# Local attention: v as the stationary operand, probabilities divided before they are turned, four blocks in flight

## The edit

In the product with v, v becomes the stationary operand (64 columns of weights) and the turned probabilities move (128 columns). The two heads of a pair go to the two halves of the partitions of ps_ov, so that the result already has the layout that the output projection takes: the turn of the output, its buffer wa_on and the wait for it go. The division by the row sums moves ahead of the turn: VectorE multiplies the probabilities of the first four heads by the reciprocals, GpSimd those of the last four. The masked scores are written to the probabilities' buffer, which now exists twice (sm goes), and the exponential is taken in place. The order of each engine is written anew as one turn over blocks at several offsets, with up to four blocks in flight; the loop holds four blocks, and the first and last turns are written out. Functions not shown keep their operations and change only in how they are told their block, their guards and their waits.

```diff
+VRING = 4
+
+
+class At:
+
+    def __init__(self, b, known, half):
+        self.b, self.half = b, half
+        self.par, self.ring = known % 2, known % VRING
+
+    def from_block(self, n):
+        return not isinstance(self.b, int) or self.b >= n
+
+
+def block_turns(eng, turn, lowest, highest):
+
+    FIRST = VRING
+    end = (NB - highest) // VRING * VRING
+
+    def fixed(t):
+        turn(lambda off: At(t + off, t + off, (t + off) // 2) if 0 <= t + off < NB else None)
+
+    for t in range(-highest, FIRST):
+        fixed(t)
+    with eng.Fori(FIRST // VRING, end // VRING) as i:
+        for c in range(VRING):
+            turn(lambda off: At(i * VRING + (c + off), c + off, i * (VRING // 2) + (c + off) // 2))
+    for t in range(end, NB - lowest):
+        fixed(t)
+
+
...
         kT = sb("kT", [P, PAIRS, 2, P])
-        vv = sb("vv", [P, VRING * INNER])
-        sm = sb("sm", [P, 2, HG, 2 * P])
-        mn = sb("mn", [P, 2, HG])
-        pr = sb("pr", [P, 2, HG, 2 * P])
-        den = sb("den", [P, 2, FH])
-        rden = sb("rden", [P, FH])
+        vv = sb("vv", [P, VRING, INNER])
+        pr = sb("pr", [P, 2, 2, HG, 2 * P])
+        mn = sb("mn", [P, 2, 2, HG])
+        den = sb("den", [P, 2, 2, HG])
+        rden = sb("rden", [P, 2, 2, HG])
         pT = sb("pT", [P, 2, HG, 2, P])
-        on = sb("on", [P, FH, FD])
         oT = sb("oTb", [P, PAIRS, P])
...
         @block.gpsimd
         def _(pool):
...
+            def normalize_probs(x):
+                if x:
+                    pool.wait_ge(s["inverted"], x.b * 2 + 2 + ONE)
+                    nc.gpsimd.tensor_tensor(pr[:, x.par, 1], pr[:, x.par, 1], bcast(rden[:, x.par, 1], 2, 2 * P), ALU.mult)\
+                      .then_inc(s["p_normed1"], 1)
+
+            def turn(at):
+                rotate(at(0), 0, s["rot_q"])
+                stage_h(at(1))
+                scale_tables(at(1))
+                rotate(at(0), 1, s["rot_k"])
+                normalize_probs(at(-1))
...
         @block.tensor
         def _(pe):
...
-            def values(b, par, g):
-                pe.wait_ge(s["p_kept"], b * 2 + (g + 1) + ONE)
-                if g == 0:
-                    pe.wait_ge(s["f1_ready"], b + ONE)
-                    pe.wait_ge(s["v_kept"], b + 1 + ONE)
-                at = [((b + (VRING if slot == par else VRING - 1)) % VRING) * INNER for slot in range(2)]
-                for xx in range(PAIRS // 2):
-                    for r in range(2):
-                        h = 2 * (g * (PAIRS // 2) + xx) + r
...
+            def turn_probs(x, g, qk):
+                if x:
+                    pe.wait_ge(s[f"p_normed{g}"], x.b + 1 + ONE)
+                    if g == 1:
+                        pe.wait_ge(s["p_kept"], x.b * 2 + 1 + ONE)
+                    elif qk:
+                        pe.wait_ge(s["q_kept"], qk.b + 1 + ONE)
+                        pe.wait_ge(s["k_kept"], qk.b + 1 + ONE)
+                    else:
+                        pe.wait_ge(s["p_kept"], x.b * 2 + ONE)
+                    for hh in range(HG):
                         for slot in range(2):
-                            mm = nc.tensor.matmul(ps_o[:, h // 2, (h % 2) * FD:(h % 2 + 1) * FD], pT[:, g, r * 2 + xx, slot, :],
-                                                  vv[:, ds(at[slot] + h * FD, FD)], start=(slot == 0), stop=(slot == 1))
-                mm.then_inc(s["valued"], 1)
-
-            def turn_out(b):
-                pe.wait_ge(s["on_ready"], b + 1 + ONE)
-                for x in range(PAIRS):
-                    mm = nc.tensor.transpose(ps_o[:, x, :], on[:, 2 * x:2 * x + 2, :].rearrange("p h d -> p (h d)"), c.ident[:])
-                mm.then_inc(s["o_turned"], 1)
-
...
-                if not is_last(b):
-                    turn_qk(ahead[0])
-                if not is_first(b):
-                    project_out(b - 1)
+                            mm = nc.tensor.transpose(ps_t[:, hh // 2, ((hh % 2) * 2 + slot) * P:((hh % 2) * 2 + slot + 1) * P],
+                                                     pr[:, x.par, g, hh, slot * P:(slot + 1) * P], c.ident[:])
+                    mm.then_inc(s["p_turned"], 1)
+
+            def values(x, g):
+                if x:
+                    pe.wait_ge(s["p_kept"], x.b * 2 + (g + 1) + ONE)
+                    if g == 0:
+                        pe.wait_ge(s["v_kept"], x.b + 1 + ONE)
+                        if x.from_block(1):
+                            pe.wait_ge(s["f1_ready"], x.b + ONE)
+                    before = (x.ring - 1) % VRING
+                    for xx in range(PAIRS // 2):
+                        y = g * (PAIRS // 2) + xx
+                        for slot in range(2):
+                            for r in range(2):
+                                mm = nc.tensor.matmul(ps_o[FD * r:FD * r + FD, y, :], vv[:, x.ring if slot == x.par else before, (2 * y + r) * FD:(2 * y + r + 1) * FD],
+                                                      pT[:, g, r * 2 + xx, slot, :], start=(slot == 0), stop=(slot == 1))
+                    mm.then_inc(s["valued"], 1)
+
...
+            def turn(at):
+                project(at(1), 0)
+                project(at(1), 1)
+                turn_qk(at(0))
+                values(at(-2), 0)
+                values(at(-2), 1)
+                scores(at(0), 0)
+                turn_probs(at(-1), 0, at(0))
+                project(at(1), 2)
+                scores(at(0), 1)
+                project_out(at(-2))
+                turn_probs(at(-1), 1, None)
...
         @block.scalar
         def _(act):
...
+            def softmax(x, g):
+                if x:
+                    act.wait_ge(s["maxed"], x.b * 2 + (g + 1) + ONE)
+                    for hh in range(HG):
+                        nc.scalar.activation(pr[:, x.par, g, hh, :], pr[:, x.par, g, hh, :], ACT.Exp, bias=mn[:, x.par, g, hh:hh + 1],
+                                             scale=-1.0, accum_out=den[:, x.par, g, hh:hh + 1]).then_inc(s["exped"], 1)
+
...
+            def turn(at):
+                square(at(0))
+                keep_probs(at(-2), 0)
+                keep_v(at(0))
+                softmax(at(-1), 0)
+                norms(at(0))
+                keep_probs(at(-2), 1)
+                softmax(at(-1), 1)
+                keep_q(at(0))
+                keep_out(at(-2))
...
         @block.vector
         def _(dve):
...
-            def scale_out(b):
-                dve.wait_ge(s["valued"], b * 2 + 2 + ONE)
-                dve.wait_ge(s["recip"], b + 1 + ONE)
-                dve.wait_ge(s["o_turned"], b + ONE)
-                nc.vector.tensor_tensor(on[:], ps_o[:].rearrange("p x (r d) -> p (x r) d", d=FD), bcast(rden[:], 2, FD), ALU.mult)\
-                  .then_inc(s["on_ready"], 1)
-
...
+            def mask_scores(x, g):
+                if x:
+                    dve.wait_ge(s["scored"], x.b * 2 + (g + 1) + ONE)
+                    if x.from_block(2):
+                        dve.wait_ge(s["p_turned"], x.b * 2 - 3 + g + ONE)
+                    mask = masks[:, 1 + x.par if x.from_block(1) else 0, :]
+                    nc.vector.tensor_tensor(pr[:, x.par, g].rearrange("p (r x) n -> p r x n", r=2), ps_s[:].rearrange("p r (x n) -> p r x n", x=2),
+                                            bcast(bcast(mask, 1, 2), 1, 2), ALU.add).then_inc(s["masked"], 1)
...
+            def invert(x, g):
+                if x:
+                    dve.wait_ge(s["exped"], x.b * FH + HG * (g + 1) + ONE)
+                    nc.vector.reciprocal(rden[:, x.par, g], den[:, x.par, g]).then_inc(s["inverted"], 1)
+
+            def normalize_probs(x):
+                if x:
+                    dve.wait_ge(s["inverted"], x.b * 2 + 1 + ONE)
+                    nc.vector.tensor_tensor(pr[:, x.par, 0], pr[:, x.par, 0], bcast(rden[:, x.par, 0], 2, 2 * P), ALU.mult)\
+                      .then_inc(s["p_normed0"], 1)
...
+            def turn(at):
+                tables(at(0), 0)
+                keep_k(at(-1))
+                normalize_probs(at(-2))
+                invert(at(-2), 1)
+                tables(at(0), 1)
+                mask_scores(at(-1), 0)
+                minimum(at(-1), 0)
+                sums(at(0))
+                mask_scores(at(-1), 1)
+                clip(at(0))
+                minimum(at(-1), 1)
+                normalize(at(0))
+                invert(at(-1), 0)
+                residual(at(-3))
```

More of the change, by code:

```diff
@@ L62 @@
     "rinv v_kept sind rot_q rot_k normed qk_turned q_kept k_kept scored masked maxed exped "
[L63 removed]
+    "inverted p_normed0 p_normed1 p_turned p_kept valued o_kept outp f1_ready").split()
 MLP = ("w_loaded staged0 staged1 mean_done cen_ready sq_ready var_done ln_done rstd_ready norm_done h_ready "
@@ L1155, in window_attention @@
         block = t.enter_context(nc.Block())
[L1157 to L1168, removed]
         @block.sync
@@ L1188, in _ @@
         def _(pool):
[L1189 to L1211, removed]
+            def stage_h(x):
```

(191 more changed lines are left out.)

144 lines of the change are left out of this document (55 added, 89 removed).

## The program it belongs to

```python
h = shift_token(x)
q, k, v = jnp.split(h @ wqkv, 3, axis=-1)          # 8 heads of 64
q = l2norm(q) * qs
k = l2norm(k) * ksc
q, k = rotary_xpos(q, k)
# 32 blocks of 128 tokens; keys: the block and the one before
sim = jnp.einsum('bhwid,bhwjd->bhwij', bq, bk)
sim = jnp.where(mask, -jnp.finfo(sim.dtype).max, sim)
attn = jax.nn.softmax(sim, axis=-1)
out = jnp.einsum('bhwij,bhwjd->bhwid', attn, bv)
x = x + o @ wo
```

## The kernel as it stood

| | |
|---|---|
| time, median of 3 runs | 4727.31 us (4722.9 to 4728.77) |
| profiled execution, its own time | 4726.38 us |
| its span | 4724.5 us |
| TensorE matmul busy (PE) | 4495.7 us, 95% |
| weight loads (PEld) | 2199.5 us, 47% |
| VectorE (DVE) | 3808.3 us, 81% |
| ScalarE (ACT) | 3420.4 us, 72% |
| GpSimd (POOL) | 3109.0 us, 66% |

### Its profile

One profiled execution on the slowest core, in us unless ns is written; L12 is line 12 of the kernel. 1 busy time (PEld: TensorE's weight loads), 2 busy tenths in 40 slices (PEclk: granted clock), 3 DMA queues, 4 the chain that ended last, 5 costly groups with the idle time before them and its releaser, 6 DMA issues. The chain is left out here.

```text
span 4724.5 us, 146715 instructions
## 1 busy us (share of the span) xinstructions
PE 4495.7 (95%) x49556; PEld 2199.5 (47%) x49556; DVE 3808.3 (81%) x5640; ACT 3420.4 (72%) x4607; POOL 3109.0 (66%) x2078
## 2 busy tenths in 40 slices
PE   8899999999999999999999997699998989999899
PEld 5344444444444444444444442277774436777543
DVE  6799999999999999999999997566663336666433
ACT  6799999999999999999999995255553225555322
POOL 5899999999999999999999995222221012222110
PEclk9899999999999999999999998899999999999999
DMA  5400100100000011011000002300000000000000
GB/s 174 154 18 26 30 25 19 30 28 16 30 28 19 26 29 27 17 30 29 15 30 28 22 24 85 108 4 4 4 3 19 0 24 4 4 4 4 0 14 22
DMA packets 136783, 139.10 MB, mean 29 GB/s; under 512 B 43353, under 2 KB 103937, under 8 KB 136705
## 3 DMA queue, kind: packets, MB, share of 16 engines
q1 hardware_dynamic: 136704, 138.27, 9.6%
HBM read 92.05 MB, written 46.14 MB: 29 GB/s over the span
## 5 line engine op out<-in xcount | busy, mean ns | idle before, releaser
L763 POOL TENSOR_TENSOR y<-y 128x1024 f32<-128x1024 f32 x1408 | 2618.7, 1893 | 65.4 <-ACT y L858 65.0
L894 DVE TENSOR_TENSOR wt<-ps_n,y 128x512 f32<-128x512 f32 x4096 | 2608.0, 686 | 37.3 <-PE ps_n L781 17.7
L858 ACT ACTIVATE y<-ps_d 128x1024 f32<-128x1024 f32 x2048 | 1990.2, 1032 | 178.9 <-PE ps_d L781 100.4
L781 PE MATMUL ps_n<-qr,kr 96*32 96x512 bf16 x16384 | 1424.5, 380 | 0.0
L781 PE MATMUL ps_d<-qf,kf 96*32 96x512 bf16 x16416 | 1245.3, 379 | 13.4 <-PEq L136 13.4
L801 PE MATMUL ps_o<-wt,v_pair 128*32 128x512 f32 x8200 | 1065.1, 595 | 7.0 <-DVE wt L894 0.5
L781 PEld LDWEIGHTS ps_n<-qr,kr 96*32 96x32 bf16 x16384 | 433.2, 95 | 817.5 <-DVE wt L894 591.8
L781 PEld LDWEIGHTS ps_d<-qf,kf 96*32 96x32 bf16 x16416 | 436.4, 96 | 602.8 <-issue 257.5
L866 ACT ACTIVATE y<-y 128x1024 f32<-128x1024 f32 x640 | 681.4, 1065 | 0.0
L1380 ACT ACTIVATE wa_pr<-wa_sm,wa_mn 128x256 f32<-128x256 f32 x512 | 254.2, 497 | 324.6 <-DVE wa_mn L1463 324.6
L1207 POOL TENSOR_TENSOR wa_u<-wa_u,wa_vs 128x256 f32<-128x256 f32 x64 | 46.8, 731 | 660.9 <-DVE wa_vs L1431 660.9
(11 more groups left out here) (160 smaller groups left out, 3958.2 us busy)
## 6 DMA issues: line engine op xcount, KB each, us to landing
qk_parts<-p SPq DMA_DIRECT2D x48, 512.0 KB, 3.9
value_groups<-osb SPq DMA_DIRECT2D x512, 32.0 KB, 1.6
og<-value_groups SPq DMA_DIRECT2D x32, 512.0 KB, 7.1
kf<-qk_parts SPq DMA_DIRECT2D x64, 96.0 KB
kr<-qk_parts SPq DMA_DIRECT2D x64, 96.0 KB
qf<-qk_parts SPq DMA_DIRECT2D x128, 48.0 KB
qr<-qk_parts SPq DMA_DIRECT2D x128, 48.0 KB
xn<-in_L_attn_x SPq DMA_DIRECT2D x8, 512.0 KB, 5.1
```

Source lines behind the costliest of these rows:

```text
L763: nc.gpsimd.tensor_tensor(y[:, r], y[:, r], y[:, r], ALU.mult).then_inc(sq_pool, 1)
L781: mm = nc.tensor.matmul(out[COLS * g:COLS * (g + 1)], stationary[:, at + COLS * g:at + COLS * (g + 1)], moving, start=True, stop=True)
L858: nc.scalar.activation(y[:, u % YRING], ps_d[:, u % 2], ACT.Abs_reciprocal_sqrt).then_inc(rsqrt_done, 1)
L894: nc.vector.tensor_tensor(wt[:, tile % WRING, :], ps_n[:, tile % NRING, :], y[:, u % YRING, tile % 2, :], ALU.mult).then_inc(w_ready, 1)
```

## On the chip

The edit saved 4.6% of the run time.

The changed kernel takes 4510.7 us (median of 4 runs, 4508.52 to 4511.88) against 4728.04 us before, measured beside it: a ratio of 0.9541, 95% interval 0.9526 to 0.9556.

The account below looks back on a forecast made before the run. The prediction took TensorE to bound the two local-attention stages: 64 x about 2.2 us saved a block = 140 us, less some 10 us for longer fill and drain, gives 4597 us, range 4540 to 4655.

Parts of the forecast that it names:

- TensorE bounds the stage, every microsecond counts 64 times: Two local-attention stages: TensorE, busy 192.39 of 200 us, sets the time; each microsecond saved counts over 32 blocks, 2 layers.
- The product with v goes from 3.8 us to between 1.9 and 2.9, as the two halves overlap: Values products on TensorE: 0.06 to 0.09 us per instruction, 1.9 to 2.9 us a block instead of 3.8.
- The old product was limited by loading 128 columns of weights: Old values products: 0.119 us for 64 moving columns against 0.14 for 256 in the scores, so loading limits, not streaming.
- Column groups overlap in the first attention, 0.130 us against 0.595: First attention: products in four column groups of 32 take 0.130 us busy time per instruction against 0.595 for one.
- The turn of the output is worth 0.66 us: Local attention, TensorE: removing the turn of the output takes away 0.66 us a block.
- The period falls from 16.8 us to 14.2 to 15.2: Local attention, one block: period of 16.8 us by VectorE's instruction count; afterwards TensorE sets 14.2 to 15.2 us.
- Fill and drain cost some 10 us more: Ends of the two local-attention stages: longer fill and drain take some 10 us off the gain.
- VectorE rises from 11.7 to about 12.5 us a block and stays behind TensorE: VectorE, local attention: larger scaling and a small reciprocal add about 0.7 us on 11.7 a block; VectorE close behind TensorE.
- The way to the other side: Local attention: halves don't overlap, normalisation makes TensorE wait 2 us more a block than saved; some 4790 us; slower 0.05.

## Afterwards

### Why the prediction was wrong

The kernel became faster, as forecast, and for the reason forecast, but by 217 us where 131 were predicted (4597 us, range 4540 to 4655; measured 4510.7).

The main cause of the gain: in local attention TensorE sets the time, and it lost 3.02 of its 16.95 us a block. In what follows, the slot of a step is the time from its start to the start of the next step on TensorE, the period is the time from one block to the next, and the new form is the product with v stationary in two column halves, with the division ahead of the turn of the probabilities and no turn of the output. Of the 3.02 us, 1.56 are the product with v, where two heads now stream at the same time in two column halves, and 1.30 the turn of the output with the wait behind it. With the old roles in the product put back, alone, the changed kernel took 4611.9 us, 101 us more, and its period grew by 1.6 us, 64 times. With the 16 instructions of each half kept apart by other work it took 4631.0 us, no better than with the old roles.

The order is what makes this gain possible. Four kernels, timed against kernels before of 4727 and 4728 us, form a table:

| | old order | new order, four blocks in flight |
|---|---|---|
| old form | 4727.3 us | 4643.7 us |
| new form | 4789.5 us | 4510.7 us |

The new form alone made the kernel 62 us slower in the old order. TensorE then waited 1.14 us a block for GpSimd's division of the probabilities and 1.59 us for the norms behind it, which made the period 17.5 us, and in about one block of four its granted clock fell behind these waits to the lower of its levels of 1.2 and 2.4 GHz for some 3.4 us, which took another 1.6 us. Under the new order the same form is worth 133 us. The new order alone, with the old form, gave 84 us and a period of 15.94, so it is not the larger part by itself, but it hides both the division and the waits that TensorE had.

Point by point:

- *TensorE bounds the stage, every microsecond counts 64 times.* Right: it was busy 192 of 200 us and is now busy 200 of 200, and a period 1.6 us longer cost 101 us.
- *The product with v goes from 3.8 us to between 1.9 and 2.9, as the two halves overlap.* The mechanism is right, shown by the kernel with the halves kept apart. It ends at 1.90 us, the best of the range, but starts from 3.46 us and not from 3.8: the prediction took the busy time of a row for its slot. The two differences nearly cancel, so that the saving of 1.56 us lies inside the forecast 0.9 to 1.9 partly by luck.
- *The old product was limited by loading 128 columns of weights.* This was argued from the scores, 0.14 us for 256 moving columns, and that comparison does not hold: in the trace two score instructions start 7 ns apart every 0.216 us, so that 0.14 is not the time of one. Better evidence stands beside it: instructions of the old product start 0.112 us apart with 64 moving columns, and those of the output projection also 0.112 us apart with 128, both with 128 columns of weights. So the moving columns did not set the old pace. No run tested the loads alone. With the halves kept apart, 16 instructions of half the width took 1.89 us, as much as 16 of the output projection with full width; 128 moving columns take that time anyway, so this does not say what narrower loads are worth where the halves overlap.
- *Column groups overlap in the first attention, 0.130 us against 0.595.* The overlap is real, but 0.595 us is how long one instruction lasts, and instructions follow each other faster than that without column groups too: those of the projections, with the same 512 moving columns, last 0.59 us and start 0.43 apart. Against 0.43 the gain is 3.3 times and not 4.6.
- *The turn of the output is worth 0.66 us.* **This term was mis-sized, and it is the largest error of the sum.** Its slot was 1.30 us: behind it TensorE waited 0.65 us until ScalarE had emptied the buffer for the turn of q and k. That wait was a few lines below the rows used, and it went with the order: with the new order alone the turn had a slot of 0.53 us. The term thus gave 0.64 us more a block, 41 us in all.
- *The period falls from 16.8 us to 14.2 to 15.2.* It fell from 16.95 to 13.93. Beside the wait, 0.21 us came from the projections, which the sum did not have (why they became shorter, no run isolates). In all a block saves 3.02 us where 2.2 were summed: 53 of the missing 86 us. The old period, counted from VectorE's instructions, was 0.15 us too short, which does not touch the sum.
- *Fill and drain cost some 10 us more.* Wrong in sign, **the second step that failed**: they cost 10 us less a stage, 20 us in all (in layer 1 the stage was 20.1 us longer than 32 periods before and 10.0 after). This is the other 30 us. More turns were counted as more time, but a turn that holds only a part of its work is short. In the kernel before, TensorE waited 4.27 us for the norms of the first block and then turned q and k; from the end of this wait on the granted clock was 0.50, its lower level of 1.2 GHz, for 10 us, which cost 3.9 us in layer 1 by the durations of the steps there. In the changed kernel the second block's projections of q and k run while the first block is normalised, 7.7 us after the first projection, and the clock there was 1.00. The new order with the old form also had 1.00 there and about 14 us of fill and drain, so that most of the change came with the order; how the rest divides stays open.
- *VectorE rises from 11.7 to about 12.5 us a block and stays behind TensorE.* It stays behind, with 170.79 of 200 us. The rise did not come: it is busy 11.9 us a block before and after. Its durations add up to 12.4 and 12.8 us, and these overlap; one small step, the clip of the norms, went from 0.37 to 0.17 us. GpSimd's new product took 1.895 us, as forecast, and its 6.1 us a block are the 4.2 and 1.9 of the sum.
- *The way to the other side: the halves don't overlap and TensorE waits 2 us more a block than it saves, some 4790 us.* The sum does not come out: 64 times 2 us on top of 4727 is 4855 us, and 4790 would be 1 us a block. The second half of the thought is real, in the old order: the new form there took 4789.5 us, without any loss from the halves, and that the number agrees is luck. Halves kept apart cost 120 us by themselves.

### What to carry to other kernels

When TensorE sets the time, sum its slots from start to start over one whole period, with the waits inside, and not the busy times of the rows that go: here a wait of 0.65 us beside the removed step and a sign at fill and drain held most of the error. A product with 64 stationary and 128 moving columns was worth pairing in two column halves only with the instructions of the halves in turn; parted, it was as slow as with full width. A form that adds a step to the chain of a block needs an order that keeps work of other blocks between the links: the same form was worth 133 us with such an order and cost 62 us in the one old order that was tried.

### What the runs showed of the hardware

- TensorE begins matmuls of the other column half before those queued for the first half are through, as far as the distances between starts tell: with eight instructions of the left half and then eight of the right, in place of taking the halves in turn, they went from 109 ns to 57 and 53 ns around each change of half. The 32 matmuls took 2.49 us, between 1.90 (halves in turn) and 3.78 (halves parted by other work).
- The granted clock fell behind waits that were short: in the kernel with the new form alone, waits of 1.14 and 1.59 us with 1.09 us of work between them stood ahead of some 3.4 us at the lower level, but in one block of about four only.
- VectorE and GpSimd held each other up. In the kernel with the new form alone, VectorE's clip of 128x16 took 0.86 us in place of 0.17 and ended with GpSimd's product; GpSimd's copy of 128x128 took 1.29 us in place of 0.29 while VectorE's norms ran:

```profile
3309.15 1.89 POOL L1205 TENSOR_TENSOR wa_pr<-wa_pr,wa_rden 128x1024 f32<-128x1024 f32 x1 [3.60 <-DVE wa_rden L1469]
3310.21 0.86 DVE L1442 TENSOR_SCALAR wa_ss<-wa_ss 128x16 f32<-128x16 f32 x1
...
3312.50 1.23 DVE L1449 TENSOR_TENSOR wa_qkn<-wa_u,wa_rn 128x1024 f32<-128x1024 f32 x1 [1.43 <-POOL wa_u L1216]
...
3312.59 1.29 POOL L1192 COPY wa_hst<-f 128x128 f32 x1
```

The Trainium skill, page "GPSIMD Engine Reference", Specifications, says that GpSimd shares its memory interfaces with VectorE and that they collide with VectorE's instructions in a 2-port mode or with two inputs in SBUF. The norms have two such inputs, and the trace agrees, with the copy 1.0 us longer. In the kernel before, the clip took 0.37 us, with GpSimd at work beside it. In the changed kernel it takes 0.17 us, as GpSimd is idle or just through when it comes; here the new order took a collision away that nobody had aimed at.
- GpSimd's own division (two inputs, 1.89 us) was not made longer by VectorE's reduction beside it in the same stretch: not every pair collides.
